# Another order of the scan steps beside the experts' matmuls, and another PSUM bank for the experts' transposes

**Profile.** How to read it: one execution, slowest core, us unless ns; L and a number is a source line. 1 busy time by engine, 2 the same in 40 slices (tenths; PEclk the granted TensorE clock), 3 DMA queues, 4 the chain that set the end, 5 groups by cost and what they waited for, 6 DMA issues and landing times. The chain is left out here.

```text
span 3624.9 us, 44297 instructions; the slowest of 8 cores (3562.2 to 3624.9 us)
## 1 busy us (share of the span) xinstructions
PE 2836.7 (78%) x15306; PEld 1353.2 (37%) x15306; DVE 1370.3 (38%) x1388; ACT 1160.8 (32%) x1469; POOL 541.0 (15%) x465
## 2 busy tenths in 40 slices
PE   3343779999999993688787777778787885199999
PEld 3343334444444441233333333333333332044444
DVE  5554531111345553244443433333344431123333
ACT  2221112111122221445455555545565553000000
POOL 0000000000000002222222223222222310011110
PEclk7555799999999996799999999899999997599999
DMA  3220523434388886577777677667777775944442
GB/s 97 76 82 30 68 57 75 84 65 73 47 76 76 77 77 111 112 157 161 156 149 150 146 147 157 154 135 149 151 152 162 168 151 126 204 133 159 139 143 73
DMA packets 321828, 426.37 MB, mean 118 GB/s; under 512 B 165928, under 2 KB 229928, under 8 KB 316880
## 3 DMA queue, kind: packets, MB, share of 16 engines
q0 software_dynamic: 138128, 227.30, 37.9%
q1 hardware_dynamic: 171968, 162.68, 18.0%
q10 hardware_dynamic: 11520, 33.56, 2.6%
HBM read 494.70 MB, written 107.75 MB: 166 GB/s over the span
## 5 line engine op out<-in xcount | busy, mean ns | idle before, releaser
L1484 PE MATMUL psumAll<-wo_s,ygc 128*128 128x512 bf16 x2048 | 449.3, 382 | 73.8 <-DMA ygc<-ygt 73.8
L686 PE MATMUL psumAll<-wz,xnTb 128*128 128x512 bf16 x2048 | 457.0, 386 | 48.2 <-ACT z L759 48.1
L1138 PE MATMUL psumAll<-xgT,wring 128*128 128x512 bf16 x1920 | 476.4, 405 | 14.4 <-DVE xgT L1293 11.6
L1153 PE MATMUL psumAll<-wring,hT 128*128 128x512 bf16 x1920 | 482.0, 397 | 5.0 <-ACT hT L1229 2.1
L662 PE MATMUL psumAll<-xnTb,wx 128*128 128x512 bf16 x2176 | 470.0, 379 | 1.2 <-ACT z L759 1.2
L785 DVE SCALAR_TENSOR_TENSOR cacc<-psumAll,convw_s,cacc 128x2047 f32<-128x2047 f32 (+2 forms) x102 | 239.5, 2348 | 246.4 <-ACT cacc L730 239.3
L1484 PEld LDWEIGHTS psumAll<-wo_s,ygc 128*128 128x128 bf16 x2048 | 200.2, 98 | 322.4 <-issue 87.1
L686 PEld LDWEIGHTS psumAll<-wz,xnTb 128*128 128x128 bf16 x2048 | 201.8, 99 | 301.4 <-issue 71.2
L662 PEld LDWEIGHTS psumAll<-xnTb,wx 128*128 128x128 bf16 x2176 | 212.8, 98 | 258.3 <-issue 2.1
L1138 PEld LDWEIGHTS psumAll<-xgT,wring 128*128 128x128 bf16 x1920 | 192.1, 103 | 266.8 <-issue 89.6
L1153 PEld LDWEIGHTS psumAll<-wring,hT 128*128 128x128 bf16 x1920 | 180.7, 101 | 226.6 <-issue 62.8
(11 more groups left out here) (195 smaller groups left out, 2996.0 us busy)
## 6 DMA issues: line engine op xcount, KB each, us to landing
ysl<-yst SPq DMA_DIRECT2D x240, 128.0 KB
wx<-winT POOLq DMA_DIRECT2D x34, 512.0 KB, 9.0
xt<-x SPq DMA_DIRECT2D x16, 1024.0 KB, 4.8
wz<-winT POOLq DMA_DIRECT2D x8, 2048.0 KB, 23.6
zs<-z SPq DMA_DIRECT2D x128, 128.0 KB, 1.8
xts<-xt SPq DMA_DIRECT2D x32, 512.0 KB, 8.6
xq<-xts SPq DMA_DIRECT2D x64, 256.0 KB
zq<-zs SPq DMA_DIRECT2D x64, 256.0 KB
```

What stands on the lines that cost most here:

```text
L686: m = e.matmul(pb[tt % 2][:, :], self.xnT[:, k, tt * 128:(tt + 1) * 128], wb[:, k], start=(k == 0), stop=(k == KT - 1))
L1138: m = e.matmul(pb[u % 2][:, 0:SB], w[:, d], xgT[:, d], start=(d == 0), stop=(d == KT - 1))
L1153: m = e.matmul(pb[2 + u % 2][:, :], hT[:, j * SB + i * 128:j * SB + (i + 1) * 128], w[:, j % 4], start=(j == 0), stop=(j == 7))
L1484: m = e.matmul(pb[n % 4][:, :], ygc[b][:, j * 128:(j + 1) * 128], wslice(dsl)[:, j * 512:(j + 1) * 512], start=(j == 0), stop=(j == 31))
```

**Starting point.**

| | before |
|---|---|
| time, median of 3 (lowest, highest) | 3639.23 us (3636.31, 3689.3) |
| profiled execution: its time, span of its slowest core | 3626.44 us, 3624.9 us |
| TensorE matmul busy, whole span | 2836.7 us (78%) |
| VectorE, ScalarE, GpSimd busy | 1370.3, 1160.8, 541.0 us |
| software DMA queue | 227.30 MB, 37.9% of 16 engines |

**Computes.**

```python
xn = layernorm(x)
x = x + attn(xn) + ffn(xn)

def attn(h):                       # 64 heads of 64, state 128; causal scan
    z, xBC, dt = split(h @ in_proj_w.T)
    x, B, C = split(silu(conv4(xBC) + conv_b))
    dt = softplus(dt + dt_bias);  X = x * dt;  Adt = dt * -exp(A_log)
    A_cum = cumsum(Adt within a chunk);  L = exp(segsum(Adt))
    Y_diag = einsum('bcln,bcsn,bhcls,bcshp->bclhp', C, B, L, X)
    states = einsum('bcln,bhcl,bclhp->bchpn', B, exp(A_cum[-1] - A_cum), X)
    prev = recurrence over chunks(states, exp(A_cum[-1]))   # zero ahead of the first
    Y_off = einsum('bcln,bchpn,bhcl->bclhp', C, prev, exp(A_cum))
    y = Y_diag + Y_off + x * D
    y = y * rsqrt(mean(y * y) + eps) * silu(z) * norm_w
    return y @ out_proj_w.T

def ffn(h):                        # scores: softmax over the best 2 of 8 experts
    up = einsum('td,ehd->teh', h, Wup) + bup
    down = einsum('teh,eoh->teo', silu(up), Wdown) + bdown
    return einsum('te,teo->to', scores, down)
```

**Modification.** The items of the scan are put into the plan in another order: of step p+1 x and the decay matmuls, of step p yoff, yd and st, of step p-1 yt, in turns. The first four steps have no yoff: their y and their state are copied out of PSUM, and P32 and P16 aren't cleared. Experts' rows are transposed into the banks of up (0 and 1 in turn) in place of bank 4. The multiplication of the decay by C·B (times_g) and the waits move along.

```diff
@@ make_plan
         for p in range(-1, NI + 1):
-            if p + 1 < NI:
-                items += [("x", p + 1, 0)] + [("dec", p + 1, k) for k in range(4)]
-            if 0 <= p < NI:
-                items += [("yoff", p, 0), ("yd", p, 0), ("st", p, 0)]
-            if p >= 1:
-                items.append(("yt", p - 1, 0))
+            now = ["x", "dec0", "yoff", "dec1", "yt", "dec2", "yd", "dec3", "st"]
+            for name in now:
+                i = p + {"x": 1, "d": 1, "y": 0, "s": 0}[name[0]] - (name == "yt")
+                if 0 <= i < NI and not (name == "yoff" and i < 4):
+                    items.append((name[:3], i, int(name[3])) if name[0] == "d" else (name, i, 0))
@@ phaseFB
+        up16 = [pb[n][:, :].bitcast(BF16) for n in range(2)]
@@ sync
-                elif kind == "yoff" and a + 3 < NI:
+                elif kind == "yd" and a + 3 < NI:
                     load_x(a + 3)
@@ pool
-            e.wait_ge(s_set, 2)
...
-                    if a < LAST:
+                    if 4 <= a < LAST:
...
-                        if a >= 4:
-                            e.wait_ge(s_p16, a - 3)
+                        e.wait_ge(s_p16, a - 3)
                         e.tensor_tensor(
                             P32[:, sl].rearrange("p (h q) -> p h q", h=16),
@@ tensor
-            e.wait_ge(s_set, 2)
...
-                    tx_free()
+                    if a * 2 * NST + k >= 2:
+                        e.wait_ge(s_tre, a * 2 * NST + k - 1)
+                    if a >= 1:
+                        e.wait_ge(s_silu, 8 * a)
                     for j in range(8):
                         d = (k % 2) * 8 + j
-                        t = e.transpose(tx16[:, j * 128:(j + 1) * 128],
+                        t = e.transpose(up16[k % 2][:, j * 128:(j + 1) * 128],
                                         xg[q][:, d * 128:(d + 1) * 128], self.id16[:, :])
                     t.then_inc(s_tr, 1)
-                    turn[0] = (s_tre, a * 2 * NST + k + 1)
...
                 elif kind == "yd":
-                    e.wait_ge(s_ev1, a + 1)
+                    if a >= 4:
+                        e.wait_ge(s_ev1, a - 3)
+                    elif a >= 1:
+                        e.wait_ge(s_pa, a)
@@ scalar
                         e.wait_ge(s_pa, a - 1)
-                        e.wait_ge(s_yoff, a - 1)
+                        if a - 2 >= 4:
+                            e.wait_ge(s_yoff, a - 5)
                         e.activation(P16[:, sl], P32[:, sl], AF.Copy).then_inc(s_p16, 1)
@@ vector
-            e.memset(P32[:, :], 0.0).then_inc(s_set, 1)
-            e.memset(P16[:, :], 0.0).then_inc(s_set, 1)
...
+                elif kind == "dec" and k == 1 and 1 <= a <= 4:
+                    times_g(a - 1)
...
-                elif kind == "dec" and k == 3 and a == 0:
-                    times_g(a)
                 elif kind == "yoff":
-                    e.wait_ge(s_yoff, a + 1)
-                    if a >= 2:
-                        e.wait_ge(s_sq, a - 1)
-                        e.wait_ge(s_yg, a - 1)
+                    e.wait_ge(s_yoff, a - 3)
+                    e.wait_ge(s_sq, a - 1)
+                    e.wait_ge(s_yg, a - 1)
                     e.tensor_tensor(by_head(yv[a % 2][:, :]), by_head(pall[:, 3072:4096]),
                                     self.eatok[:, hd].unsqueeze(2).broadcast_to([128, 16, PP]),
                                     ALU.mult).then_inc(s_ev1, 1)
-                    if a + 1 < NI:
-                        times_g(a + 1)
+                    times_g(a)
                 elif kind == "yd":
+                    if a < 4:
+                        if a >= 2:
+                            e.wait_ge(s_sq, a - 1)
+                            e.wait_ge(s_yg, a - 1)
+                        e.wait_ge(s_yd, a + 1)
+                        e.tensor_copy(yv[a % 2][:, :], pall[:, 3072:4096]).then_inc(s_ev2, 1)
+                        continue
...
                 elif kind == "st":
-                    if a < LAST:
+                    if a < 4:
                         e.wait_ge(s_st, a + 1)
-                        e.wait_ge(s_pg, a + 1)
+                        e.tensor_copy(P32[:, sl], pall[:, 3072:4096]).then_inc(s_pa, 1)
+                    elif a < LAST:
+                        e.wait_ge(s_st, a + 1)
+                        e.wait_ge(s_pg, a - 3)
                         e.tensor_tensor(P32[:, sl], P32[:, sl], pall[:, 3072:4096],
                                         ALU.add).then_inc(s_pa, 1)
```

More of the change, by code:

```diff
@@ L942, in phaseFB @@
         s_pat = self.sem("dr_pattern_loaded")
-        s_set = self.sem("state_cleared")
         s_xq = [self.sem(f"xq_loaded{b}") for b in range(3)]
@@ L1174, in tensor @@
                     c, q = a // 4, a % 4
[L1175 to L1181, removed]
+                    e.wait_ge(s_p16, a - 3)
+                    if a - 1 < LAST:
+                        e.wait_ge(s_pa, a)
+                    else:
+                        e.wait_ge(s_ev2, a)
                     for n in range(2):
@@ L1293, in vector @@
                     e.tensor_copy(xgT[:, g * 8:(g + 1) * 8, i * 128:(i + 1) * 128],
-                                  tx16.rearrange("p (j c) -> p j c", j=8)).then_inc(s_tre, 1)
+                                  up16[g].rearrange("p (j c) -> p j c", j=8)
+                                  ).then_inc(s_tre, 1)
                 elif kind == "x":
```

**Outcome.** The kernel now needs 8.3% less time.

The changed kernel takes 3357.74 us (median of 4 runs) against 3654.22 us for the kernel before in the same session: the ratio is 0.917, 95% interval 0.907 to 0.927. (In some executions, whatever the kernel, the cores of one die run at a lower clock: the ratios and the times of executions from here on leave those out, though the medians contain them, and what is left is 3349.79 to 3363.18 us of the changed kernel and 3636.31 to 3689.3 us of the kernel before.) In the profiled executions the slowest core's span went from 3624.9 to 3350.7 us, 274.2 us less.

The account below looks back on a forecast made before the run. TensorE was taken to set the middle stage's pace, its idle time mostly waits for neighbours in the plan. Waits 190, start 5, clock and pipeline 35 sum to 230 us: 3639 - 230 = 3409 us, range 3345 to 3490.

Parts of the forecast that it names:

- The named waits: Middle stage: TensorE's waits for neighbours in the plan and bank 4, 252.7 us, or 234.5 us without the start; about 190 us go.
- four fifths: Middle stage: share of the 234.5 us of TensorE waits expected to go, about 190 us.
- the one allowed for: Middle stage, reason some waits stay: one item between is not always enough, and the state cast directly follows its add.
- clock and pipeline: Middle stage: fewer gaps bring the clock of 0.93 nearer 1.0 and refill the matmul pipeline less; 35 of some 85 us.
- The start: Start of the stage: little gain, since the next experts' rows land behind queued weights (24.20 us of waiting); 5 us counted.
- The other side: Waits only move to VectorE's and ScalarE's in-order queues, TensorE regains under 60 us, 3580 us or more; within 2% had 0.06.
- the fifth that the prediction left standing: Middle stage: the part of the 234.5 us of TensorE waits expected to stay when four fifths, about 190 us, go.
- the add ahead of the state cast: Scan in the middle stage: the cast now directly follows this add, a reason some waits stay; no size of its own.

**Why the prediction was right.**

The prediction was 3409 us, 3345 to 3490, faster at 0.92; 3357.74 us was measured. The direction, the mechanism and the range held, and the gain was larger than the 230 us that were forecast.

**Main cause.** TensorE, which sets the pace of the stage with scan and experts, no longer waits for the item just ahead of it in the plan. Its idle time from the first up matmul to the last transpose fell from 306.0 to 107.9 us and its busy time from 1260.88 to 1192.68 us, together 266.3 of the 274.2 us by which the profiled span shrank. The order is the larger part: with the new order (and uncleared state) but the experts' rows still transposed through bank 4, the kernel is at 0.9505 of the time before; with the old order and the new banks at 0.981; with both at 0.917. These ratios come from different sessions; the profiled executions say it more closely. That stretch, as the mean of the eight cores, took 1554.8 us before, 1365.5 us with the order alone, 1487.6 us with the banks alone and 1271.4 us with both. So the order alone gives 189 us, the banks alone 67 us, and both 283 us, 27 us more than the two together. The waits show where these lie: with the new order alone TensorE's waits between the two streams of transposes at bank 4 were 99.0 us, where they had been about 64 us.

**The named waits.** The step was: TensorE waits 252.7 us for the Relu between two decay matmuls, for VectorE's evictions ahead of yd and st, and for bank 4 with the transposes of experts' rows and of x; without 18.2 us at the start that is 234.5 us, of which four fifths (190 us) go. Of these 234.5 us, 33.1 us are left (31.8 for the Relu, 1.3 for st), so 201 us went, 86%. Waits that the sum didn't name (17.6 us of experts' transposes behind the eviction of yt, 14.4 us of yt behind that of the experts' transposes, some more) went too, and new ones came; the net is 198.1 us. This term was sized well, though the four fifths had no working behind it and most of what stayed has another cause than the one allowed for (below), so that its closeness is in part luck. Putting neighbours back showed that the waits are causal: with the decay matmuls side by side again the Relu wait rose from 31.8 to 118.8 us and the kernel by about 98 us; with st directly behind yd its wait rose from 1.3 to 35.4 us and the kernel by some 42 us.

**The mis-sized term: clock and pipeline, 35 us where 68.2 us were measured.** The prediction worked out some 85 us from a granted clock of 0.93 and took 35 of them. The 85 us were near what the clock cost before, the choice of 35 had no working behind it. The trace before could have said more: sixteen matmuls of one kind took 5.30 us behind a wait of 2.67 us at a granted clock of 0.67, and 3.61 us behind a short one at 1.00. There a gap cost itself and again 1.7 us. Over the stretch TensorE was busy at the lower of the clock's two levels (1.2 GHz in place of 2.4) for 161.8 us before and for 67.2 us after. A matmul takes about twice as long there (0.43 us in place of 0.23 us), so by this estimate half of these times is lost, 81 us before and 34 us after: some 47 of the 68.2 us are the clock. The mean granted clock gives some 39 us: 5% of 1566.9 us (78 us) was not granted before, 3% of 1300.6 us (39 us) after. The other 20 to 30 us would be gaps that no longer break the overlap of one matmul with the next (219 waits of TensorE before, 74 after); that part is argued, not shown.

**The start: 5 us counted, 1.5 us measured.** That the clears did not matter was right: the third tile of experts' rows held TensorE up for 24.20 us before and for 26.13 us after. Putting the clears and the first yoffs back moved the first up matmul by 0.8 us, and the whole time by no more than the executions scatter (3346.6 to 3375.6 us with them, 3349.8 to 3363.2 us without).

**The other side.** It was that waits move to VectorE's and ScalarE's queues, for 3580 us or more. Some did: TensorE now waits 24.1 us for VectorE's evictions of the experts' transposes (11.6 us before) and 14.1 us for the Silu (2.1 us before). The largest new one is another: ScalarE stands 128.4 us (11.5 us before) waiting for stores of the experts' results, and the Relu behind it in its queue comes late. With six tiles in place of four for those results that wait fell to 2.2 us and TensorE's Relu wait from 31.8 to 9.9 us. So much of the fifth that the prediction left standing comes from these stores, not from neighbours in the order; for the add ahead of the state cast, which the prediction named, ScalarE waits only 0.8 us. SyncE issues a store within 0.7 us of its eviction's end in both traces, so the stores don't queue up there; from issue to landing they took some 4 us before and some 8 us after (medians of those whose landing the trace recorded, 166 and 237 of 240), while the DMA share went from 0.71 to 0.89. That the share is what makes them late is not shown.

**What to carry to other kernels.**

Where engines walk one list in order and two streams are interleaved by cost, look at who stands next to whom inside the slower-moving stream: the waits of the pace-setting engine, listed by releaser, name the pairs, and one independent item between them was enough here (54.5 to 1.3 us for st). Count more than the wait itself: where the decay matmuls were put side by side again, TensorE's idle time rose by 73 us and its busy time by another 25 us. Give two streams that meet at one buffer a buffer each in the same change, since a better order can bring them there more often (64 us of waits at bank 4 became 99.0 us), and then look for rings on the way out that were sized for the slower pace.

**What the runs showed of the hardware that was not expected.**

- In the stage before, where TensorE is 80% busy and none of its waits is longer than 3.1 us, the granted clock fell again and again: 0.67 over sixteen matmuls behind 2.67 us of waiting, against 1.00 behind 1.10 us. Not every such wait did it: of the 18 waits of 2.4 us or more there, 11 were soon followed by the lower level.
- A queue's wait for a store reaches TensorE by way of ScalarE: with the DMA share up from 0.71 to 0.89, ScalarE's wait for 128 KB stores that SyncE issues went from 11.5 to 128.4 us, while GpSimd issued as many weight gathers in less time; with six tiles for the stores TensorE's Relu wait fell from 31.8 to 9.9 us. The share alone doesn't set the wait: it was 8.4 us at a share of 0.83 (new order, old bank) and 79.1 us at 0.82 (decay matmuls side by side). The Trainium skill, "DMA: Bandwidth & Descriptors", section "Issuing engines are not separate DMA queues", says that transfers run on the same 16 engines and interleave, whichever engine started them; the trace agrees in so far as the stores landed later, some 8 us after their issue in place of 4, when the gathers came closer together.
- Table loads take three quarters as long on ScalarE as the two functions that they serve: between 1480 and 2700 us after the change 121 table loads of 1283 ns, in turns for Silu and Exp, took 155.3 us (77.0 and 78.3), and Silu and Exp themselves 203.1 us (76.3 and 126.8). The Trainium skill, "ScalarE: Activation LUTs", section "What ACT_TABLE_LOAD costs", gives 1283 ns for the load, and the trace agrees with a mean of 1283 ns.
